# Operand sums of the down weights in items of twice the size, with one buffer, in a two-level Strassen-like FFN kernel

## The chip, the cores and the metric

The kernel runs on the 8 NeuronCores of one Trainium2 chip. Each core works on 2048 of the 16384 rows of x with all weights, and no core waits for another. The metric is the device time in microseconds of the slowest core. An execution's own time comes with its profile: the span from the first to the last instruction of the slowest core, and a little around it.

## The reference

The input is x, (4, 4096, 2048) in f32: 16384 rows of 2048. In short:

```
LN(v) = (v - mean(v)) / sqrt(var(v) + 1e-5)
attn(x)[t] = w0-weighted decaying prefix sum + w1[t] * decaying prefix sum (decay 1.0) + bias
x = x + LN(attn(LN(x)))
v = LN(x)
h = silu(v @ w_gate) * (v @ w_up)          # 2048 -> 8192
h = of each 4 neighbours keep the 2 of largest |h|, else 0
x = x + LN(h @ w_down)                     # 8192 -> 2048
```

## The kernel before

**Stages.** The attention part (two scans a row tile on VectorE, statistics on ScalarE) prepares 16 tiles of 128 rows. Its output y is stored to `yd` in DRAM; its normalised, transposed form stays on chip as `vT`. It overlaps the next stage, except for its first four tiles.

**Gate/up stage.** The 2048 rows form 4 groups g of 512, the 8192 inner columns 16 spans sp of 512. A unit is one pair (g, sp); there are 64, in the order of the table `BLOCKS`. A unit has four slots r = 0..3: in each, 32 matmuls of 128x512 make gate and up for 128 inner columns in two PSUM banks (three pairs of banks in turn), ScalarE writes `silu(gate)` to `sg`, and VectorE multiplies it with up into `h`. PE may begin slot q only when the product of slot q-3 is done. Behind slot 3, VectorE masks the unit's `h` (lines 790 to 810), and SP stores it to `hsd`. The weights `wpk` come from `gu` on the POOL queue, cast from f32 on the way; a span's four loads serve all groups of its block: one group in the first 5 units, then 2, 3 (units 15 to 29), 2 (units 30 to 39) and 4 (units 40 to 63).

**Down stage.** h @ w_down is done by blocks with one level of Strassen's method: 7 products M1 to M7 instead of 8, over pairs P of row groups, even and odd inner spans, and the two halves of the output columns. Its left operands are sums of four blocks of `h` (a11, a12, a21, a22), its right operands sums of four blocks of w_down (b11, b12, b21, b22). Both sets are made during the gate/up stage and kept in DRAM in bf16: `hcd` and `wdc`. The stage then has 2*7*4 = 56 pieces of 64 matmuls (line 662); a piece loads `pb` (2 MB, from `wdc`) and `pa` (1 MB, from `hcd`, or from `hsd` for M3 and M6), with five buffers each.

**The sums of w_down.** An item is one inner block of four. `load_wf(k)` (SP, line 428) brings 4 blocks of 1024 columns, 2 MB of f32, into one of two buffers `wf`; `sum_w(k)` (VectorE, lines 752 to 758, slot 1) makes five sums in the matching `wo`; `cast_w(k)` (ScalarE, slot 2, lines 974 and 977) copies the two plain operands and stores all seven, 1.75 MB, to `wdc` (line 981). `wo` lies on the same memory as the later blocks of `wf`: each buffer is loaded again when its store has landed. There are 32 items, at the units `W_UNIT` = 16, 17, 18, 20, 21, 23, ... 62.

**The sums of h.** An item is a pair P with two neighbouring spans of both its groups. `load_aw(n)` (SP, line 438) loads 2 MB from `hsd` to `aw`; `sum_a(n)` (VectorE, lines 764 to 771, slot 2) makes the sums; `store_aw(n)` (SP, lines 446 to 451) stores 2.5 MB to `hcd`. There are 16 items, at the units of `A_ITEMS` (17, 20, 23, 26, 29, 32, 35, 38, 41, 44, 48, 51, 55, 58, 63, and the last behind the stage).

**What sets the order.** Each engine runs one list of instructions with waits in it, made by Python loops over the 64 units. SP's list holds the stores of `h`, the loads `wf` and `aw` and the stores of `aw`, and later `pb` and `pa`; SP stops at the first that must wait. Its transfers form one queue of the 16 DMA engines; those of ScalarE (the `wdc` stores) form a second, the weights of POOL a third. A planner places the attention steps only, before unit 16.

Of the kernel before, what the change touches and what calls it, by code (L numbers as in the profile page):

```python
# [179 lines left out]
NWI = NCH // 2  # L180
W_UNIT = [16 + 46 * k // (NWI - 1) for k in range(NWI)]
# [33 lines left out]
def build_core():  # L215
# [3 lines left out]
    wd_d = nc.dram_tensor("wd", [NWI, 128, 4 * HD], F32, kind="ExternalInput").ap()  # L219
# [8 lines left out]
    hc_d = nc.dram_tensor("hcd", [NP, 5, 2 * NS, 128, 4 * G], BF16, kind="Internal").ap()  # L228
    hs_d = nc.dram_tensor("hsd", [NG, NSP, 128, 4 * G], BF16, kind="Internal").ap()
# [3 lines left out]
    with st:  # L233
# [60 lines left out]
        wf = [AA(f"wf{i}", 4 * HD, F32, R1 + 20480 * i) for i in range(2)]  # L294
        wo = [AA(f"wo{i}", PRODS * HD, BF16, R1 + 20480 * i + 6144) for i in range(2)]
# [40 lines left out]
        d_wf = [sem(f"d_wf{i}") for i in range(2)]  # L336
# [3 lines left out]
        d_ws = [sem(f"d_ws{i}") for i in range(2)]  # L340
# [53 lines left out]
        def _(y):  # L394
# [21 lines left out]
            def store_h(u):  # L416
                g, sp = UNITS[u]
                y.wait_ge(s_hs, u + 1)
                y.dma_start(out=hs_d[g, sp, :, :],
                            in_=h[u % 3][:, :]).then_inc(d_hs[u % 3], 16)  # L420

            def load_wf(k):

                if k == 0:
                    attention_done(y)
                elif k > 1:
                    y.wait_ge(d_ws[k % 2], 16 * (k // 2))
                y.dma_start(out=wf[k % 2][:, :],
                            in_=wd_d[k, :, :]).then_inc(d_wf[k % 2], 16)

            def load_aw(n):
# [5 lines left out]
                for a in range(2):  # L437
                    y.dma_start(out=aw[:, 8 * G * a:8 * G * (a + 1)]
                                .rearrange("p (s c) -> p s c", s=2),
                                in_=hs_d[2 * P + a, 2 * m:2 * m + 2, :, :]  # L440
                                .rearrange("s p c -> p s c")).then_inc(d_aw, 16)

            def store_aw(n):
                _, P, m = A_ITEMS[n]
                y.wait_ge(s_aw, 4 * n + 4)
                y.dma_start(out=hc_d[P, 0:3, m, :, :].rearrange("j p c -> p j c"),
                            in_=aw[:, 0:12 * G].rearrange("p (j c) -> p j c", j=3)
                            ).then_inc(d_as, 16)
                y.dma_start(out=hc_d[P, 3, m, :, :],
                            in_=aw[:, 16 * G:20 * G]).then_inc(d_as, 16)  # L450
                y.dma_start(out=hc_d[P, 4, m, :, :], in_=ax[:, :]).then_inc(d_as, 16)

            def load_pb(n):
# [15 lines left out]
            def load_pa(n):  # L469
# [10 lines left out]
                if p in COMB:  # L480
                    y.wait_ge(d_as, 48 * (max(A_NUM[P, 2 * sc], A_NUM[P, 2 * sc + 1]) + 1))
                    src = hc_d[P, COMB[p], 2 * sc:2 * sc + 2, :, :]
                elif p == M3:
                    src = hs_d[2 * P, 4 * sc:4 * sc + 4:2, :, :]
                else:
                    src = hs_d[2 * P + 1, 4 * sc + 1:4 * sc + 4:2, :, :]
                y.dma_start(out=pa[b].rearrange("p (s c) -> p s c", s=2),
                            in_=src.rearrange("s p c -> p s c")).then_inc(d_pa[b], 16)
# [5 lines left out]
            for u in range(NU):  # L494
                for r in range(4):
# [9 lines left out]
                    if r == 0 and u == W_UNIT[0] - 1:  # L505
                        load_wf(0)
                        load_wf(1)
                    if r == 1 and u + 1 in A_AT and u + 1 < NU:
                        load_aw(A_AT[u + 1])
                    if r == 2 and u - 1 in W_AT and W_AT[u - 1] + 2 < NWI:  # L510
                        load_wf(W_AT[u - 1] + 2)
                    if r == 3:
                        if u in A_AT and u < NU - 1:
# [10 lines left out]
            store_aw(A_AT[NU - 1])  # L524
# [165 lines left out]
        def _(v):  # L690
# [381 lines left out]
```

## Time and profile before

| what | us |
|---|---|
| three runs: lowest, median, highest | 2725.66, 2811.02, 3231.70 |
| the profiled execution's own time | 2719.84 |
| its span, slowest core (the cores: 2707.4 to 2718.3) | 2718.3 |
| PE busy | 2556.0 (94%) |
| VectorE busy | 1289.3 (47%) |
| ScalarE busy | 633.8 (23%) |

The profile is of one execution, on its slowest core. The span divides at 113.9 us (first gate/up matmul) and 1914.6 us (last of them). The mean granted clock of the matmul engine was between 0.993 and 0.995 of full speed on every core. A busy share says little by itself: whether a transfer or a sum matters is seen from who waited for whom, and from where PE stood idle.

### The profile page before, as it was taken

To read this page: it belongs to the slowest core of one execution; us is meant where nothing else is said; L and a number is where in the kernel's file an instruction comes from. 1 tells how busy PE (TensorE), PEld (TensorE's weight loads), DVE (VectorE), ACT (ScalarE), POOL (GpSimd) and SP (SyncE) were. 2 spreads that over 40 slices of the span, in tenths; PEclk is the share of its full clock that TensorE was granted. 3 is DMA by queue.
4 is the path that set the end of the run, shared out by engine and by line. 5 is a ranking of instruction groups with operands and counts; after the bars stand their busy time and mean duration, and the time that the engine had idled before them with its cause. 6 is when DMAs were issued, how large, how long until landed. Compare 5 with 4: busy or idle time off the path is not lost.

```text
span 2718.3 us, 30881 instructions; the slowest of 8 cores (2707.4 to 2718.3 us)
## 1 busy us (share of the span) xinstructions
PE 2556.0 (94%) x11793; PEld 1169.8 (43%) x12032; DVE 1289.3 (47%) x1394; ACT 633.8 (23%) x860; POOL 136.2 (5%) x261
## 2 busy tenths in 40 slices
PE   0499999999999999899999999999989999999998
PEld 0244444444444444344444444444434444444443
DVE  7999889354555444545465454554200124200135
ACT  5787776211111111111111111111000001200003
POOL 1011000000000000000000000000000000000001
PEclk9999999999999999999999999999999999999999
DMA  9899767669999999999997887966798668985566
GB/s 196 166 187 201 180 140 135 149 150 231 219 233 222 223 214 227 220 228 214 237 227 163 221 203 209 230 174 183 239 303 292 229 226 283 330 296 230 232 232 217
DMA packets 128496, 590.84 MB, mean 217 GB/s; under 512 B 10208, under 2 KB 10208, under 8 KB 110944
## 3 DMA queue, kind: packets, MB, share of 16 engines
q1 hardware_dynamic: 62160, 386.98, 43.0%
q0 software_dynamic: 37008, 143.15, 32.2%
q10 hardware_dynamic: 29184, 58.72, 9.4%
q8 instruction: 98, 1.61, 0.3%
q14 instruction: 46, 0.38, 0.1%
HBM read 531.67 MB, written 167.77 MB: 257 GB/s over the span
## 4 chain that ended last, share of the span: by engine, by line
PE 78%; DMA 15%; DVE 4%; issue 2%; ACT 1%; SPq 0%; POOL 0%; DVEq 0%; ACTq 0%; POOLq 0%
PE ps L635 28%; PE ps L632 26%; PE ps L662 24%; DMA aw<-hsd 7%; DMA hcd<-ax 5%; DMA yb<-yd 1%; DMA pa<-hcd 1%; DMA bb_s<-bb 1%; DMA out<-ch 1%; DVE S L717 0%; PE ps L610 0%; DMA xt<-x 0%; DVE S L724 0%; DVE S L728 0%; DVE xt L741 0%
## 5 line engine op out<-in xcount | busy, mean ns | idle before, releaser
L635 PE MATMUL ps<-vT,wpk 128*128 128x512 bf16 x4096 | 1555.8, 380 | 9.7 <-ACT vT L966 0.8
L632 PE MATMUL ps<-vT,wpk 128*128 128x512 bf16 x3929 | 1493.3, 380 | 16.8 <-DVE h L786 16.8
L662 PE MATMUL ps<-pb,pa 128*128 128x512 bf16 x3512 | 773.3, 380 | 18.6 <-DMA pa<-hcd 11.7
L632 PEld LDWEIGHTS ps<-vT,wpk 128*128 128x128 bf16 x4096 | 400.8, 98 | 503.3 <-issue 22.6
L635 PEld LDWEIGHTS ps<-vT,wpk 128*128 128x128 bf16 x4096 | 401.1, 98 | 483.2 <-issue 3.4
L662 PEld LDWEIGHTS ps<-pb,pa 128*128 128x128 bf16 x3584 | 351.0, 98 | 440.7 <-issue 19.7
L786 DVE TENSOR_TENSOR h<-sg,ps 128x512 bf16<-128x512 f32 x256 | 175.1, 685 | 650.5 <-ACT sg L997 646.3
L997 ACT ACTIVATE sg<-ps 128x512 f32<-128x512 f32 x256 | 152.4, 596 | 1237.1 <-PE ps L635 1200.4
L818 DVE TENSOR_TENSOR ch<-ch,ps 128x512 f32<-128x512 f32 x64 | 43.8, 684 | 398.3 <-ACT ch L1026 225.6
L559 POOL DMA_DIRECT2D wpk<-gu x208 | 110.0, 534 | 1668.8 <-PE ps L635 1595.2
L1026 ACT COPY ch<-ps 128x512 f32<-128x512 f32 x64 | 36.8, 588 | 366.5 <-PE ps L662 366.5
L610 PE MATMUL ps<-eye_s,vst 128*128 128x128 bf16 x256 | 20.1, 242 | 105.7 <-ACT vst L952 105.7
L810 DVE TENSOR_TENSOR h<-h,habs 128x2048 bf16<-128x2048 bf16 x64 | 78.4, 1225 | 7.0 <-DVE habs L807 0.5
L807 DVE TENSOR_TENSOR habs<-habs,t 128x2048 bf16<-128x2048 bf16 x64 | 78.4, 1225 | 6.7
L846 DVE SCALAR_TENSOR_TENSOR ch<-ch,rz,yb 128x1024 f32<-128x1024 f32 x32 | 39.6, 1280 | 71.7 <-DMA yb<-yd 71.7
L711 DVE TENSOR_TENSOR_SCAN S<-dvc,S 128x2048 f32<-128x2048 f32 x16 | 70.8, 4424 | 1.3
L717 DVE TENSOR_TENSOR_SCAN S<-dvc,u 128x2048 f32<-128x2048 f32 x16 | 70.7, 4418 | 0.2
L764 DVE TENSOR_TENSOR aw<-aw 128x2048 bf16<-128x2048 bf16 x16 | 19.5, 1221 | 100.1 <-DMA aw<-hsd 100.1
L610 PEld LDWEIGHTS ps<-eye_s,vst 128*128 128x128 bf16 x256 | 18.2, 109 | 109.2 <-issue 106.4
L820 DVE TENSOR_TENSOR ch<-ch,ps 128x512 f32<-128x512 f32 x32 | 21.9, 684 | 88.5 <-ACT ch L1026 88.5
L1013 ACT ACTIVATE ch<-ch,nbz 128x1024 f32<-128x1024 f32 x32 | 36.7, 1148 | 98.9 <-DVE ch L846 98.1
L590 POOL DMA_DIRECT2D out<-ch x30 | 15.8, 532 | 757.2 <-ACT ch L1013 755.4
(68 smaller groups left out, 1163.9 us busy)
## 6 DMA issues: line engine op xcount, KB each, us to landing
pb<-wdc SPq DMA_DIRECT2D x56, 2048.0 KB, 10.6
wpk<-gu POOLq DMA_DIRECT2D x208, 512.0 KB, 18.3
wf<-wd SPq DMA_DIRECT2D x32, 2048.0 KB, 19.8
wdc<-wo ACTq DMA_DIRECT2D x32, 1792.0 KB, 35.5
pa<-hcd SPq DMA_DIRECT2D x40, 1024.0 KB, 12.6
hsd<-h SPq DMA_DIRECT2D x64, 512.0 KB, 13.5
aw<-hsd SPq DMA_DIRECT2D x32, 1024.0 KB, 21.0
hcd<-aw SPq DMA_DIRECT2D x16, 1536.0 KB, 25.0
```

The lines of the kernel that those rows point to most:

```text
L559: p.dma_start(out=wpk[BUF[n]][:, q * HB:(q + 1) * HB], in_=gu_d[c, :, q * HB:(q + 1) * HB]).then_inc(d_wg[BUF[n]], 16)
L632: t.matmul(gp[q % 3], wp[:, 256 * k:256 * k + 128], mv, start=(k == 0), stop=(k == KT - 1), skip_group_check=True)
L635: mm = t.matmul(pp[q % 3], wp[:, 256 * k + 128:256 * k + 256], mv, start=(k == 0), stop=(k == KT - 1), skip_group_check=True)
L662: mm = t.matmul(bank[i], pa[n % NPB][:, c * G + rt * 128:c * G + rt * 128 + 128], pb[n % NPB][:, c * HD + q * 512:c * HD + q * 512 + 512], ...
L711: v.tensor_tensor_scan(S0[:, :], dvc[:, 0:1].broadcast_to([128, D]), S0[:, :], 0.0, ALU.mult, ALU.add).then_inc(s_att, 1)
L717: v.tensor_tensor_scan(S1[:, :], dvc[:, 1:2].broadcast_to([128, D]), u_[:, :], 0.0, ALU.mult, ALU.add).then_inc(s_att, 1)
L786: v.tensor_tensor(hb[:, r * G:(r + 1) * G], sg[q % 2][:, :], pp[q % 3], ALU.mult).then_inc(s_h, 1)
L807: v.tensor_tensor(h3, h3, t1[:, :].unsqueeze(1).broadcast_to([128, 4, G]), ALU.is_ge).then_inc(s_msk, 1)
L810: v.tensor_tensor(hb[:, :], hb[:, :], habs[:, :], ALU.mult).then_inc(s_hs, 1)
L818: v.tensor_tensor(c, c, bank[i], ALU.add).then_inc(s_za, 1)
L846: v.scalar_tensor_tensor(zc, zc, rz[:, i:i + 1], yb[yi][:, c * HD:(c + 1) * HD], ALU.mult, ALU.add).then_inc(s_o, 1)
L997: s.activation(sg[q % 2][:, :], gp[q % 3], AF.Silu).then_inc(s_silu, 1)
```

## The change

- An item of w_down is now two inner blocks of four: 4 blocks of 2048 columns, 4 MB of f32, seven results, 3.5 MB. There are 16 items, at every third unit: 16, 19, ... 61. The host lays out `wd` accordingly.
- There is one buffer `wf` with `wo` on its later part, 40 KB per partition as the two before. `load_wf(k)` waits for the store of item k-1, and is issued two units behind item k-1 instead of one unit behind item k-2.
- The first two sums stand in slot 1, the other three in slot 2, the casts in slot 3. The rows of a `wdc` store are 4 KB instead of 2.
- `hsd` and `hcd` hold the data of two spans side by side in one row of 8 KB; `aw` and `pa` loads read one row where they read two.
- The `aw` item of unit 63 is stored in slot 3 of that unit, ahead of the last `h` store, not behind it.

The diff without the new layouts of `wd` on the host, the semaphores' declarations, and the final wait of ScalarE:

```diff
@@ -177,8 +177,8 @@
-NWI = NCH // 2
-W_UNIT = [16 + 46 * k // (NWI - 1) for k in range(NWI)]
+NWI = NCH // 4
+W_UNIT = [16 + 3 * k for k in range(NWI)]
 W_AT = {u: k for k, u in enumerate(W_UNIT)}
@@ -225,8 +225,8 @@
     wdc_d = nc.dram_tensor("wdc", [PRODS, NS, 128, 8 * HD], BF16, kind="Internal").ap()
-    hc_d = nc.dram_tensor("hcd", [NP, 5, 2 * NS, 128, 4 * G], BF16, kind="Internal").ap()
-    hs_d = nc.dram_tensor("hsd", [NG, NSP, 128, 4 * G], BF16, kind="Internal").ap()
+    hc_d = nc.dram_tensor("hcd", [NP, 5, NS, 128, 8 * G], BF16, kind="Internal").ap()
+    hs_d = nc.dram_tensor("hsd", [NG, 2 * NS, 128, 8 * G], BF16, kind="Internal").ap()
     y_d = nc.dram_tensor("yd", [R, D], F32, kind="Internal").ap()
@@ -291,8 +291,8 @@
-        wf = [AA(f"wf{i}", 4 * HD, F32, R1 + 20480 * i) for i in range(2)]
-        wo = [AA(f"wo{i}", PRODS * HD, BF16, R1 + 20480 * i + 6144) for i in range(2)]
+        wf = AA("wf", 8 * HD, F32, R1)
+        wo = AA("wo", PRODS * 2 * HD, BF16, R1 + 12288)
         aw = AA("aw", 5 * 4 * G, BF16, R1 + 40960)
@@ -416,17 +416,16 @@
                 y.wait_ge(s_hs, u + 1)
-                y.dma_start(out=hs_d[g, sp, :, :],
+                y.dma_start(out=hs_d[g, sp // 2, :, 4 * G * (sp % 2):4 * G * (sp % 2 + 1)],
                             in_=h[u % 3][:, :]).then_inc(d_hs[u % 3], 16)
                     attention_done(y)
-                elif k > 1:
-                    y.wait_ge(d_ws[k % 2], 16 * (k // 2))
-                y.dma_start(out=wf[k % 2][:, :],
-                            in_=wd_d[k, :, :]).then_inc(d_wf[k % 2], 16)
+                else:
+                    y.wait_ge(d_ws, 16 * k)
+                y.dma_start(out=wf[:, :], in_=wd_d[k, :, :]).then_inc(d_wf, 16)
@@ -435,20 +434,19 @@
                 for a in range(2):
-                    y.dma_start(out=aw[:, 8 * G * a:8 * G * (a + 1)]
-                                .rearrange("p (s c) -> p s c", s=2),
-                                in_=hs_d[2 * P + a, 2 * m:2 * m + 2, :, :]
-                                .rearrange("s p c -> p s c")).then_inc(d_aw, 16)
+                    y.dma_start(out=aw[:, 8 * G * a:8 * G * (a + 1)],
+                                in_=hs_d[2 * P + a, m, :, :]).then_inc(d_aw, 16)
                 y.wait_ge(s_aw, 4 * n + 4)
-                y.dma_start(out=hc_d[P, 0:3, m, :, :].rearrange("j p c -> p j c"),
+                o = slice(4 * G * (m % 2), 4 * G * (m % 2 + 1))
+                y.dma_start(out=hc_d[P, 0:3, m // 2, :, o].rearrange("j p c -> p j c"),
                             in_=aw[:, 0:12 * G].rearrange("p (j c) -> p j c", j=3)
                             ).then_inc(d_as, 16)
-                y.dma_start(out=hc_d[P, 3, m, :, :],
+                y.dma_start(out=hc_d[P, 3, m // 2, :, o],
                             in_=aw[:, 16 * G:20 * G]).then_inc(d_as, 16)
-                y.dma_start(out=hc_d[P, 4, m, :, :], in_=ax[:, :]).then_inc(d_as, 16)
+                y.dma_start(out=hc_d[P, 4, m // 2, :, o], in_=ax[:, :]).then_inc(d_as, 16)
@@ -461,8 +459,7 @@
                 if n < NS:
-                    for i in range(2):
-                        y.wait_ge(d_ws[i], 16 * 4 * (sc + 1))
+                    y.wait_ge(d_ws, 16 * 4 * (sc + 1))
                 y.dma_start(out=pb[b][:, :],
@@ -479,13 +476,14 @@
                     y.wait_ge(d_as, 48 * (max(A_NUM[P, 2 * sc], A_NUM[P, 2 * sc + 1]) + 1))
-                    src = hc_d[P, COMB[p], 2 * sc:2 * sc + 2, :, :]
-                elif p == M3:
-                    src = hs_d[2 * P, 4 * sc:4 * sc + 4:2, :, :]
+                    y.dma_start(out=pa[b][:, :],
+                                in_=hc_d[P, COMB[p], sc, :, :]).then_inc(d_pa[b], 16)
                 else:
-                    src = hs_d[2 * P + 1, 4 * sc + 1:4 * sc + 4:2, :, :]
-                y.dma_start(out=pa[b].rearrange("p (s c) -> p s c", s=2),
-                            in_=src.rearrange("s p c -> p s c")).then_inc(d_pa[b], 16)
+                    a = 0 if p == M3 else 1
+                    y.dma_start(out=pa[b].rearrange("p (s c) -> p s c", s=2),
+                                in_=hs_d[2 * P + a, 2 * sc:2 * sc + 2, :,
+                                         4 * G * a:4 * G * (a + 1)]
+                                .rearrange("s p c -> p s c")).then_inc(d_pa[b], 16)
@@ -504,13 +502,12 @@
                         load_wf(0)
-                        load_wf(1)
                     if r == 1 and u + 1 in A_AT and u + 1 < NU:
                         load_aw(A_AT[u + 1])
-                    if r == 2 and u - 1 in W_AT and W_AT[u - 1] + 2 < NWI:
-                        load_wf(W_AT[u - 1] + 2)
+                    if r == 2 and u - 2 in W_AT and W_AT[u - 2] + 1 < NWI:
+                        load_wf(W_AT[u - 2] + 1)
                     if r == 3:
-                        if u in A_AT and u < NU - 1:
+                        if u in A_AT:
                             store_aw(A_AT[u])
@@ -521,7 +518,6 @@
             store_h(NU - 1)
-            store_aw(A_AT[NU - 1])
             load_pa(3)
@@ -744,18 +740,22 @@
-            def sum_w(k):
-
-                v.wait_ge(d_wf[k % 2], 16 * (k // 2 + 1))
-                b22, b11, b12, b21 = (wf[k % 2][:, j * HD:(j + 1) * HD] for j in range(4))
-                o = {p: wo[k % 2][:, j * HD:(j + 1) * HD] for p, j in WSLOT.items()}
-                v.tensor_tensor(o[M7], b21, b22, ALU.add)
-                v.tensor_tensor(o[M4], b21, b11, ALU.subtract).then_inc(s_wv, 1)
+            wb = [wf[:, j * 2 * HD:(j + 1) * 2 * HD] for j in range(4)]
+            b22, b11, b12, b21 = wb
+            wj = {p: wo[:, j * 2 * HD:(j + 1) * 2 * HD] for p, j in WSLOT.items()}
+
+            def sum_w0(k):
+
+                v.wait_ge(d_wf, 16 * (k + 1))
+                v.tensor_tensor(wj[M7], b21, b22, ALU.add)
+                v.tensor_tensor(wj[M4], b21, b11, ALU.subtract).then_inc(s_wv, 1)
+
+            def sum_w1(k):
                 v.wait_ge(s_wv, 3 * k + 1)
-                v.tensor_tensor(o[M3], b12, b22, ALU.subtract)
-                v.tensor_tensor(o[M6], b11, b12, ALU.add).then_inc(s_wv, 1)
+                v.tensor_tensor(wj[M3], b12, b22, ALU.subtract)
+                v.tensor_tensor(wj[M6], b11, b12, ALU.add).then_inc(s_wv, 1)
                 v.wait_ge(s_wv, 3 * k + 2)
-                v.tensor_tensor(o[M1], b11, b22, ALU.add).then_inc(s_wv, 1)
+                v.tensor_tensor(wj[M1], b11, b22, ALU.add).then_inc(s_wv, 1)
@@ -777,7 +777,9 @@
                     if r == 1 and u in W_AT:
-                        sum_w(W_AT[u])
+                        sum_w0(W_AT[u])
+                    if r == 2 and u in W_AT:
+                        sum_w1(W_AT[u])
                     if r == 2 and u in A_AT:
@@ -970,18 +972,17 @@
                 s.wait_ge(s_wv, 3 * k + 3)
-                f, o = wf[k % 2], wo[k % 2]
-                s.copy(o[:, WSLOT[M2] * HD:(WSLOT[M2] + 1) * HD],
-                       f[:, HD:2 * HD]).then_inc(s_wb, 1)
+                s.copy(wo[:, WSLOT[M2] * 2 * HD:(WSLOT[M2] + 1) * 2 * HD],
+                       wf[:, 2 * HD:4 * HD]).then_inc(s_wb, 1)
                 s.wait_ge(s_wb, k + 1)
-                s.copy(o[:, WSLOT[M5] * HD:(WSLOT[M5] + 1) * HD],
-                       f[:, 0:HD]).then_inc(s_wa, 1)
-                m, kk = k // 4, k % 8
+                s.copy(wo[:, WSLOT[M5] * 2 * HD:(WSLOT[M5] + 1) * 2 * HD],
+                       wf[:, 0:2 * HD]).then_inc(s_wa, 1)
                 s.wait_ge(s_wa, k + 1)
-                s.dma_start(out=wdc_d[:, m // 2, :, kk * HD:(kk + 1) * HD]
+                kk = 2 * (k % 4)
+                s.dma_start(out=wdc_d[:, k // 4, :, kk * HD:(kk + 2) * HD]
                             .rearrange("j p c -> p j c"),
-                            in_=o.rearrange("p (j c) -> p j c", j=PRODS)
-                            ).then_inc(d_ws[k % 2], 16)
+                            in_=wo.rearrange("p (j c) -> p j c", j=PRODS)
+                            ).then_inc(d_ws, 16)
@@ -989,7 +990,7 @@
                     attn(i, step)
-                if q % 4 == 2 and q // 4 in W_AT:
+                if q % 4 == 3 and q // 4 in W_AT:
                     cast_w(W_AT[q // 4])
```

How this moves instructions is seen in the lists of the engines. SP, one round in the middle of the stage, from `aw` loads to the next (hsd<-h is the store of `h`, hcd<-aw and hcd<-ax those of the `aw` item, wf<-wd the load for w_down's sums). Before:

```order
L438 DMA aw<-hsd 128x2x2048 x2
L428 DMA wf_75<-wd 128x4096
L419 DMA hsd<-h_65 128x2048
L446 DMA hcd<-aw 128x3x2048
L449 DMA hcd<-aw 128x2048
L451 DMA hcd<-ax 128x2048
L419 DMA hsd<-h_66 128x2048
L428 DMA wf_76<-wd 128x4096
L419 DMA hsd<-h_64 128x2048
L438 DMA aw<-hsd 128x2x2048 x2
```

After:

```order
L437 DMA aw<-hsd 128x4096 x2
L419 DMA hsd<-h_65 128x2048
L444 DMA hcd<-aw 128x3x2048
L447 DMA hcd<-aw 128x2048
L449 DMA hcd<-ax 128x2048
L419 DMA hsd<-h_66 128x2048
L428 DMA wf<-wd 128x8192
L419 DMA hsd<-h_64 128x2048
L437 DMA aw<-hsd 128x4096 x2
```

Of two `wf` loads in a round one is left, of twice the size, in the place behind the `aw` stores.

VectorE, in a unit with a `wd` item, from the first product of `h` to the fourth, after the change (before, five sums of 1024 columns stood between the first and the second product):

```order
L788 TENSOR_TENSOR h_65<-sg_72,ps 128x512
L750 TENSOR_TENSOR wo<-wf 128x2048
L751 TENSOR_TENSOR wo<-wf 128x2048
L788 TENSOR_TENSOR h_65<-sg_73,ps 128x512
L755 TENSOR_TENSOR wo<-wf 128x2048
L756 TENSOR_TENSOR wo<-wf 128x2048
L758 TENSOR_TENSOR wo<-wf 128x2048
L788 TENSOR_TENSOR h_65<-sg_72,ps 128x512
L788 TENSOR_TENSOR h_65<-sg_73,ps 128x512
```

The sums now stand between three products instead of two.

SP at the end of the stage, from the `h` store of unit 62 to the final `aw` load. Before:

```order
L419 DMA hsd<-h_66 128x2048
L466 DMA pb_88<-wdc 128x8192
L487 DMA pa_83<-hcd 128x2x2048
L419 DMA hsd<-h_64 128x2048
L446 DMA hcd<-aw 128x3x2048
L449 DMA hcd<-aw 128x2048
L451 DMA hcd<-ax 128x2048
L487 DMA pa_84<-hcd 128x2x2048
L466 DMA pb_89<-wdc 128x8192
L466 DMA pb_90<-wdc 128x8192
L487 DMA pa_85<-hcd 128x2x2048
L438 DMA aw<-hsd 128x2x2048 x2
```

After:

```order
L419 DMA hsd<-h_66 128x2048
L444 DMA hcd<-aw 128x3x2048
L447 DMA hcd<-aw 128x2048
L449 DMA hcd<-ax 128x2048
L463 DMA pb_86<-wdc 128x8192
L479 DMA pa_81<-hcd 128x4096
L419 DMA hsd<-h_64 128x2048
L479 DMA pa_82<-hcd 128x4096
L463 DMA pb_87<-wdc 128x8192
L463 DMA pb_88<-wdc 128x8192
L479 DMA pa_83<-hcd 128x4096
L437 DMA aw<-hsd 128x4096 x2
```

The three stores of the `aw` item of unit 63 moved ahead of `pb` and `pa` of the third piece and of the last `h` store.

## Rows read from the trace of the kernel before

**Rows 1.** The page's first part: busy us (share of the span) and number of instructions

```profile
PE 2556.0 (94%) x11793; PEld 1169.8 (43%) x12032; DVE 1289.3 (47%) x1394; ACT 633.8 (23%) x860; POOL 136.2 (5%) x261
```

**Rows 2.** Waits of PE: engine, tile, line <- who ended it: us, times, longest

```profile
PE ps L610 <- ACT vst L952: 105.7, 4, 50.9
PE ps L632 <- DVE h L786: 16.8, 3, 10.3
PE ps L662 <- DMA pa<-hcd: 11.7, 1, 11.7
```

**Rows 3.** Timeline, PE: start, us, instruction, [idle before it <- who ended it]

```profile
1136.73 0.59 PE L632 MATMUL ps<-vT,wpk 128*128 128x512 bf16 x1 [10.30 <-DVE h L786]
...
1311.90 0.58 PE L632 MATMUL ps<-vT,wpk 128*128 128x512 bf16 x1 [5.24 <-DVE h L786]
```

**Rows 4.** Windows behind the three stops: length, busy us; granted clock, DMA share, GB/s

```profile
1136.70:1147.00 10.30, 10.05 (x35) 4.15 (x37) 9.57 (x13) 1.00 (x2) 0.00 (x0) 0.74 1.03 231
...
1311.90:1320.00 8.10, 8.10 (x28) 3.20 (x29) 7.47 (x11) 0.55 (x1) 0.00 (x0) 0.74 1.00 320
1995.80:2006.00 10.20, 10.15 (x40) 4.37 (x42) 0.00 (x0) 0.00 (x0) 0.00 (x0) 0.85 0.98 312
```

**Rows 5.** Timeline, VectorE: first sum of a late `aw` item, the product behind the five

```profile
1129.64 1.22 DVE L764 TENSOR_TENSOR aw<-aw 128x2048 bf16<-128x2048 bf16 x1 [22.39 <-DMA aw<-hsd]
...
1135.90 1.28 DVE L786 TENSOR_TENSOR h<-sg,ps 128x512 bf16<-128x512 f32 x2
```

**Rows 6.** Timeline, SP's queue: issue, us of issuing, transfer

```profile
961.62 0.32 SPq L419 DMA_DIRECT2D hsd<-h  x1
...
989.25 0.32 SPq L419 DMA_DIRECT2D hsd<-h  x1
...
1078.10 0.33 SPq L428 DMA_DIRECT2D wf<-wd  x1
```

**Rows 7.** Chain of waits: start, us, what (a DMA from issue to landing)

```profile
1038.41 42.34 DMA hcd<-ax
...
1081.41 48.14 DMA aw<-hsd
```

**Rows 8.** Tile `wdc`, the one store issued at 1025.9: us to landing

```profile
DMA to landing us min/median/max: 52.1/52.1/52.1
```

**Rows 9.** DMA from 960 to 1240: queues (packets, MB, share), issues (KB, median landing)

```profile
q0 software_dynamic: 5190, 18.91, 47.4%
q1 hardware_dynamic: 5917, 31.70, 38.6%
q10 hardware_dynamic: 5732, 11.54, 16.2%
...
wdc<-wo ACTq DMA_DIRECT2D x7, 1792.0 KB, 52.8
wf<-wd SPq DMA_DIRECT2D x6, 2048.0 KB, 22.7
```

**Rows 10.** Groups, 0 to 560 and whole `wo`: busy us or min/median/max ns, mean ns

```profile
L752 DVE TENSOR_TENSOR wo<-wf x32: 1217/1218/1225, 575.4 to 1868.2; 128x1024 bf16<-128x1024 f32 x32
...
L728 DVE TENSOR_TENSOR S<-S,S 128x2048 f32<-128x2048 f32 x16 | 36.6, 2290 | 1.1
...
L894 ACT ACTIVATE junk<-xt 128x2048 bf16<-128x2048 f32 x16 | 30.5, 1908 | 17.2 <-DMA xt<-x 16.8 <-issue 0.2
```

**Rows 11.** DMA from 640 to 960, issues: KB each, median us to landing

```profile
wdc<-wo ACTq DMA_DIRECT2D x7, 1792.0 KB, 39.4
```

**Rows 12.** DMA from 1440 to 1900, issues

```profile
wdc<-wo ACTq DMA_DIRECT2D x11, 1792.0 KB, 17.8
wf<-wd SPq DMA_DIRECT2D x9, 2048.0 KB, 16.5
```

**Rows 13.** Timeline, VectorE, the last sum of the `aw` item of unit 63

```profile
1907.78 1.23 DVE L771 TENSOR_TENSOR aw<-aw 128x2048 bf16<-128x2048 bf16 x1
```

**Rows 14.** Chain of waits at the end of the stage

```profile
1924.65 11.84 DMA hcd<-ax
...
1940.21 27.99 DMA aw<-hsd
```

More of the change, by code:

```diff
@@ L218, in build_core @@
     gu_d = nc.dram_tensor("gu", [NCH, 128, KT * 256], F32, kind="ExternalInput").ap()
-    wd_d = nc.dram_tensor("wd", [NWI, 128, 4 * HD], F32, kind="ExternalInput").ap()
+    wd_d = nc.dram_tensor("wd", [NWI, 128, 8 * HD], F32, kind="ExternalInput").ap()
     w0b_d = nc.dram_tensor("w0b", [128, D], F32, kind="ExternalInput").ap()
@@ L335, in build_core @@
         d_hs = [sem(f"d_hs{i}") for i in range(3)]
-        d_wf = [sem(f"d_wf{i}") for i in range(2)]
+        d_wf = sem("d_wf")
         s_wv = sem("s_wv")
@@ L339, in build_core @@
         s_wb = sem("s_wb")
-        d_ws = [sem(f"d_ws{i}") for i in range(2)]
+        d_ws = sem("d_ws")
         d_aw = sem("d_aw")
@@ L1014, in finish @@
                                  bias=nbz[:, i:i + 1]).then_inc(s_oa, 1)
-            for i in range(2):
-                s.wait_ge(d_ws[i], 16 * NWI // 2)
+            s.wait_ge(d_ws, 16 * NWI)
             for P in range(NP):
@@ L1040 @@
     wu = wu.transpose(1, 3, 0, 2).reshape(NCH, D, 128)
-    wdn = np.asarray(L0_ffn_w_down, np.float32).reshape(NSP // 2, 2, 128, 4, D)
-    wdn = wdn.transpose(0, 3, 2, 1, 4).reshape(NWI, 128, 4, HD)
-    wdn = np.ascontiguousarray(wdn[:, :, [3, 0, 1, 2]]).reshape(NWI, 128, 4 * HD)
+    wdn = np.asarray(L0_ffn_w_down, np.float32).reshape(NSP // 2, 2, 128, 2, 2, 2, HD)
+    wdn = wdn.transpose(0, 3, 2, 1, 5, 4, 6).reshape(NWI, 128, 4, 2 * HD)
+    wdn = np.ascontiguousarray(wdn[:, :, [3, 0, 1, 2]]).reshape(NWI, 128, 8 * HD)
     wgt = wg.reshape(NCH, KT, 128, 128).transpose(0, 2, 1, 3)
```

## The prediction

> **What bounds the kernel now.** The page's first rows come first: the matmul engine is busy 2556.0 of 2718.3 us, VectorE 47% [rows 1]. A change of transfers can give back idle time of PE and little else. The chain of waits names DMAs second, but most of those run beside matmuls; what they cost is only where PE stood idle at their end. So the second view is the waits of PE alone [rows 2]. The 105.7 us are the attention stage ahead of the first product, which the change leaves alone. Behind it PE waits 16.8 us in three stops for VectorE's `h`, and 11.7 us once for a load of `pa`.
>
> The third view is PE in order of time [rows 3]: the two long stops for `h` are 10.30 us, ending at 1136.7, and 5.24 us, ending at 1311.9; the one for `pa` ends at 1995.8. At each the clock falls to its lower level (1.2 of 2.4 GHz) for some us: the granted clock averages 0.74 over the 10.3 us behind the first stop, 0.74 over 8.1 us behind the second, 0.85 over 10.2 us at the third [rows 4]. That costs 0.26*10.3 = 2.7, 0.26*8.1 = 2.1 and 0.15*10.2 = 1.5 us more. So the stops in the gate/up stage cost 16.8+4.8 = **21.6 us**, the one in the down stage 11.7+1.5 = **13.2 us**.
>
> Why those for `h`: VectorE stood 22.39 us at the first sum of an operand item of `h`, for the item's load [rows 5]. PE stood only 10.30, so 12.1 us of such a wait are free: three pairs of PSUM banks hold it. SP's queue shows why the load was late. The `wf` load at 1078.10 [rows 6] stood at the head of SP until the `wdc` store issued at 1025.9, 52.1 us to landing [rows 8], had freed its buffer. Behind it stood the `aw` loads, issued at 1081 with 2 MB ahead of them in the same queue; the second took 48.14 us [rows 7]. In this stretch the DMA engines have no slack: the three queues' shares add up to 102%, gate/up weights alone 47.4% [rows 9].
>
> **The change, part by part.** Times count from c, the end of the first `h` product of a unit that has a `wd` item; units are 989.25-961.62 = 27.63 us apart [rows 6].
>
> *VectorE.* Five sums of 1024 columns at 1.22 us become five of 2048, at 2.29 as another f32 sum of 2048 columns [rows 10], half as often: 32*5*1.22 = 195 us become 16*5*2.29 = 183, all beside matmuls. Products come 6.9 us apart (27.63/4), so the last three sums end at c+6.9+6.9 = c+13.8, and the third product, ready at c+13.1, is 0.7 us late, far inside the 12.1. In units 55 and 58 the five sums of an `aw` item (6.4 us, [rows 5]) follow in the same place: 7 us late, still inside. Price 0. *ScalarE.* The two casts become two copies of 2048 columns at 1.91 us [rows 10], moved one product later, and end at c+17.6, ahead of the SiLU at c+19.4. Free.
>
> *The `h` operands.* The `aw` loads keep their bytes, in rows twice as long; the spacing is what changes. Every `wd` item to unit 43 stands one unit ahead of an `aw` item. SP still has a `wf` load ahead of the `h` store and the `aw` loads, but what it waits for, the `wdc` store, has landed by c+79 (below), before their turn at c+82.9. An `aw` load issued at c+82.9 behind a `wf` load that lands at c+101 (below) needs 2 MB at SP's 3.4 us per MB (38.6% of 280 us for 31.70 MB, [rows 9]) = 7, and about 13 with the weights' queue beside it: c+114. VectorE wants it in the next unit, at c+82.9+27.6+6.9 = c+117.4, and 12.1 more are free. It fits: the three stops go, **-21.6**. What is late next is the `wf` load itself.
>
> *The `wd` items.* Two buffers become one. The round is: sums and casts 17.6 us, store S, load L, and the sums again 82.9 us after the last. How late may the load be? The wait begins 6.9 us sooner than at an `aw` item, but 5*2.29+1.3 = 12.8 us of work must follow up to the end of the third product (1.28 for two products, [rows 5]) instead of 6.4+0.6 = 7.0: 12.1+6.9-5.8 = **13.2 us**. PE stands where 17.6+S+L > 96, that is S+L > 78.5, or where the load, whose turn in SP comes at c+54.7, lands after c+96.
>
> S: half the bytes take 52.8 us in the full stretch, 39.4 before it, 17.8 after [rows 9, 11, 12]. Bounds for twice the bytes: the same time (as many rows, each twice as long) and twice. The ACT queue takes 16.2% of 280 us for 7 stores [rows 9], 6.5 us each; the rest is others' turns, and several of the seven were issued while another was in flight, which one buffer rules out. I take 48 us in the full stretch, and 52.8+6.5 = 59 as the worse side. L: half takes 22.7 us there [rows 9]; bounds are its own time, 4.19*3.4 = 14.3, and twice, 45. I take 20 once it is at the head. Ahead of it in SP's queue are the stores of the `aw` item, issued when its sums end, at c+27.6+6.9+6.4 = c+41; the last takes 42.34 us to landing now [rows 7], with one `wd` store beside it instead of two some 38: c+79. An `h` store of 0.5 MB comes between, 2 us. So the load lands at c+101 (S = 48 ends at c+66, or at c+79 when the sums began 13 late, and decides little). Lateness 101-82.9 = 18, less 13.2: PE stands 5 us and loses 2 to the clock, as behind the stop of 5.24: **7 us an item**. That holds where weights come without a gap, for the items of units 34, 37 and 40. Up to unit 31 they come once in three units and end before the load begins, which then needs its 14.3 us from about c+76: c+90, free. Behind unit 40 the medians are 17.8 and 16.5 [rows 12], doubled 68.6 < 78.5: free. Together **+21**.
>
> The Trainium skill (DMA: Bandwidth & Descriptors, Queues, rings and completion order) has each DMA engine go round the queues packet by packet. By it S would hardly grow, as the number of packets stays, and the sum would be that of the lower S; no row here shows a store of longer packets.
>
> *The end.* The last but one `aw` item ends its sums at 1907.78+1.23 = 1909.0 [rows 13], but its last store goes out at 1924.65 and lands 11.84 us later, and only then the final `aw` load can go: 1940.21, 27.99 us [rows 14]. Its sums and a `pa` load follow, for which PE waits from 1995.8-11.7 = 1984.1. Now that item is stored at 1909; what holds SP is the last `h` store, which leaves at 1923 as before. With some 3 us for its landing and the issues between, the final `aw` load goes out at 1928, 12 us sooner. Little of the stop stays, and no lower clock: I take **-12.5** of 13.2. Moved behind the new store are `pb` and `pa` of the third piece; PE is then still in its last unit and has two pieces before that one: free. `pa` loads from combined `h` move the same bytes: 0.
>
> **The sum.** The profiled execution took 2719.84 us: 2719.84-21.6-12.5+21 = **2707**. It lies below the lowest of the three runs shown (2725.66) and 3% below their median, 2811.02; the forecast is in its terms. Under 2% is about what a measurement of this kernel can't tell from no change.
>
> **The rivals.** *Loads come early enough.* If the `aw` stores land by c+74 in the full stretch, the `wf` load lands by c+96 and no item stops PE: 2707-21 = 2686. For it: PE's stops thin the weights out, and fewer stores overlap. Against: [rows 9] has no gap.
>
> *The one buffer gates.* Store and load follow each other where one ran beside the other's. With S = 59 and L = 22.7+7.2 = 30 the first item is late by 17.6+59+30-82.9 = 23.7, and PE stands 10.5; from then on the round starts 13.2 late and PE stands 23.7: 10.5+2*23.7+3*2.7 = 66, total 2751. With L = 45 it is 25.5+2*38.7+8 = 111, total 2796: slower by 2.8%. With both doubled (S+L = 151) three items stand over 70 us each: over 2900. It decides from S+L = 78.5 on, and from S = 65 on SP stands at the `wf` load again with the `aw` loads behind it. The Trainium skill (Trainium Kernel Development and Optimization, Best Practices) says to double-buffer so that DMA overlaps compute; by that the change would be slower, as here. Against: 83 us are a long round, and the store has no more rows than before.
>
> *The end does not get shorter*, since `pb`, `pa` and `h` now stand together ahead of the final `aw` load: 2707+12.5 = 2719.
>
> **How the numbers follow.** Forecast 0.45; early loads 0.25; the buffer gates 0.14, of which 0.11 over 2%; the end stays 0.10; 0.06 lies outside all of these. The range goes from 2680 (2686 less the scatter of the cores) to 2775. Even with every stop named gone the kernel comes to 2685, so faster by 2% has 0.02; slower by 2% 0.11+0.02 = 0.13; the same 0.85.
>
> **What would show it.** PE's waits for `h` near 1136 and 1311 gone, VectorE's waits for `aw` too; new idle time of VectorE at the first sum of `wo`, for DMA `wf`, in units 34, 37, 40, about 18 us each, with PE stops of some 5 us; `wdc` stores of 40 to 60 us; no PE wait for `pa` near 1984. Wrong if VectorE waits for `wf` up to unit 31 too (the gate), if PE waits for `wpk`, or if stores take twice as long.

## The result and the profile after

The changed kernel took **2878.69 us** (median of five runs, 2837.41 to 3204.00); the kernel before, measured beside it, 2725.66 (2722.36 to 3231.70). In some runs of both sets the cores of a die show a lower granted clock than the others and take longer; the ratio leaves these out: **1.0425, from 1.040 to 1.045**. The change is slower by 4%, outside the range given and on the other side.

The profiled execution's span is 2835.9 us, 117.6 more than before. The page's first part and the waits of PE (line waited for: us, times, longest), to be laid beside [rows 1, 2]:

```profile
PE 2586.1 (91%) x12032; PEld 1173.1 (41%) x12032; DVE 1275.8 (45%) x1314; ACT 626.8 (22%) x828; POOL 136.1 (5%) x261
```

```profile
PE ps L606 <- ACT vst L954: 107.6, 6, 51.3
PE ps L628 <- DVE h L788: 86.0, 10, 23.3
PE ps L658 <- ACT ch L1026: 23.2, 1, 23.2
PE ps L658 <- DMA pa<-hcd: 11.0, 1, 11.0
PE ps L628 <- DMA wpk<-gu: 8.7, 3, 4.3
```

VectorE's busy time fell and no engine became a bound; PE stands. Stops for `h` rose from 16.8 to 86.0 (+69.2); four of the ten are long, 16.2 to 23.3 us each, and make 76.4 of it. The down stage has a new stop of 23.2 for `ch` (before, 3.2: +20.0). Weights stop PE for 8.7, the attention stage for 1.9 more, and `pa` for 0.7 less: together 99.1. The other 18.5, found by subtraction, are put down to work at the lower clock level. PE's busy time agrees: it rose by 30.1 us, and some 12 of these come from matmul records that are missing before (11793 of 12032). Two stretches of PE behind a stop show the lower clock, worth 0.12*20.52 = 2.5 us and 0.08*17.05 = 1.4 (length, busy us (count), granted clock, DMA share, GB/s):

```profile
783.98:804.50 20.52, 20.52 (x84) 0.88 0.44 69
888.45:905.50 17.05, 17.05 (x73) 0.92 0.31 41
```

One round, in order of time, on ScalarE's, SP's, VectorE's and PE's lists (start, us, instruction, [idle before it <- who ended it]):

```profile
794.68 0.37 ACTq L982 DMA_DIRECT2D wdc<-wo  x1
...
822.04 0.32 SPq L419 DMA_DIRECT2D hsd<-h  x1
866.75 0.33 SPq L428 DMA_DIRECT2D wf<-wd  x1
868.95 0.88 SPq L437 DMA_DIRECT2D aw<-hsd  x2
...
883.21 2.29 DVE L750 TENSOR_TENSOR wo<-wf 128x2048 bf16<-128x2048 f32 x1 [32.89 <-DMA wf<-wd]
...
888.45 0.58 PE L628 MATMUL ps<-vT,wpk 128*128 128x512 bf16 x1 [19.02 <-DVE h L788]
```

The store of `wdc` goes out at 794.68 and takes, by its own row,

```profile
DMA to landing us min/median/max: 72.0/72.0/72.0
```

so it lands at 866.7, and at that moment SP, which stood since 822, issues the `wf` load. That one is quick (16.4 us), and VectorE takes it up at once, having stood 32.89 us. This is the gate of the one buffer: store and load in a row, nothing between them. The same pattern shows at the eight items of units 19 to 40, where VectorE stood 14.6 to 37.2 us each; with two short waits later (3.3 and 0.4) its waits for `wf` come to 207.9 us, in ten. Waits for `aw` are gone from the stage.

Why does the store take 72 us? The DMA engines from 640 to 960 (busy tenths and GB/s in 40 slices; queues with packets, MB, share; issues with count, KB, median us to landing), beside [rows 11]:

```profile
DMA  9999823999999999990599999999899049999999
GB/s 158 233 306 282 280 94 42 181 172 167 162 159 157 166 163 236 307 383 6 61 183 164 164 161 158 153 156 158 217 332 388 8 65 148 156 206 240 226 299 300
...
q1 hardware_dynamic: 5183, 34.71, 40.7%
q0 software_dynamic: 4086, 14.85, 36.7%
q10 hardware_dynamic: 2736, 11.01, 15.1%
...
wf<-wd SPq DMA_DIRECT2D x3, 4096.0 KB, 17.7
wdc<-wo ACTq DMA_DIRECT2D x3, 3584.0 KB, 67.6
```

The two first rows are to be read together: where the upper shows 9 for many slices, the lower stands near 160 GB/s. The engines are full and move little. Only just behind a PE stop are they empty for a slice (0 with 6 GB/s, 0 with 8). So less is moved in a full slice than before, where full engines moved about 224 GB/s (below), and the question is why.

### The profile page after: what moved, and what is told of

It is laid out like the page before. It is cut to its first block, busy times and chain, and to the rows that moved or that the text cites. A ratio compares the mean times of both kernels' runs of the same rounds, so it can differ in the third digit from the quotient of the medians.

```text
span 2835.9 us, 30860 instructions; the slowest of 8 cores (2801.5 to 2835.9 us)
## 1 busy us (share of the span) xinstructions
PE 2586.1 (91%) x12032; PEld 1173.1 (41%) x12032; DVE 1275.8 (45%) x1314; ACT 626.8 (22%) x828; POOL 136.1 (5%) x261
## 4 chain that ended last, share of the span: by engine, by line
PE 56%; DMA 19%; DVE 8%; another core or an unknown queue 7%; ACT 4%; issue 4%; SPq 0%; POOL 0%; DVEq 0%; ACTq 0%; POOLq 0%
PE ps L658 21%; PE ps L628 18%; PE ps L631 18%; DMA wf<-wd 7%; DMA yb<-yd 4%; DMA wdc<-wo 3%; DMA xt<-x 2%; DMA wpk<-gu 1%; ACT junk L898 1%; DMA aw<-hsd 1%; DVE S L713 1%; DMA pa<-hcd 1%; DVE wo L751 1%; DVE S L724 1%
## 5 line engine op out<-in xcount | busy, mean ns | idle before, releaser
L628 PE MATMUL ps<-vT,wpk 128*128 128x512 bf16 x4096 | 1562.7, 382 | 96.3 <-DVE h L788 86.0
L631 PE MATMUL ps<-vT,wpk 128*128 128x512 bf16 x4096 | 1562.4, 381 | 0.0
L658 PE MATMUL ps<-pb,pa 128*128 128x512 bf16 x3584 | 779.6, 381 | 34.2 <-ACT ch L1026 23.2
L750 DVE TENSOR_TENSOR wo<-wf 128x2048 bf16<-128x2048 f32 x16 | 36.6, 2289 | 207.9 <-DMA wf<-wd 207.9
L606 PE MATMUL ps<-eye_s,vst 128*128 128x128 bf16 x256 | 20.1, 241 | 107.7 <-ACT vst L954 107.6
L975 ACT CAST wo<-wf 128x2048 bf16<-128x2048 f32 x16 | 30.4, 1898 | 203.5 <-DVE wo L758 203.5
L1014 ACT ACTIVATE ch<-ch,nbz 128x1024 f32<-128x1024 f32 x32 | 36.7, 1148 | 117.6 <-DVE ch L848 116.8
## 6 DMA issues: line engine op xcount, KB each, us to landing
pb<-wdc SPq DMA_DIRECT2D x56, 2048.0 KB, 10.1
wpk<-gu POOLq DMA_DIRECT2D x208, 512.0 KB, 22.3
wf<-wd SPq DMA_DIRECT2D x16, 4096.0 KB, 21.5
```

What stands on the lines that cost most here:

```text
L628: t.matmul(gp[q % 3], wp[:, 256 * k:256 * k + 128], mv, start=(k == 0), stop=(k == KT - 1), skip_group_check=True)
L631: mm = t.matmul(pp[q % 3], wp[:, 256 * k + 128:256 * k + 256], mv, start=(k == 0), stop=(k == KT - 1), skip_group_check=True)
L658: mm = t.matmul(bank[i], pa[n % NPB][:, c * G + rt * 128:c * G + rt * 128 + 128], pb[n % NPB][:, c * HD + q * 512:c * HD + q * 512 + 512], ...
```

## Experiments

**Parts of the change.** The first four ask which part costs: the size of the items, the layout of `h` in DRAM, or the early store.

`e1_old_layout` is the changed kernel with `hsd` and `hcd` laid out as before; `e2_layout_only` the kernel before with only this layout changed:

```diff
-    hc_d = nc.dram_tensor("hcd", [NP, 5, 2 * NS, 128, 4 * G], ...
-    hs_d = nc.dram_tensor("hsd", [NG, NSP, 128, 4 * G], ...
+    hc_d = nc.dram_tensor("hcd", [NP, 5, NS, 128, 8 * G], ...
+    hs_d = nc.dram_tensor("hsd", [NG, 2 * NS, 128, 8 * G], ...
```

> The changed kernel with the DRAM layout of masked h and of its sums as before (each span's 4 KB rows contiguous), the large w_down items, the one buffer and the early store kept. Theory A (the new layout writes 4 KB halves of 8 KB rows, which makes every write slower, 350 to 430 ns a packet where it was 171, and so stretches the wdc stores to 68 to 72 us from unit 19 on): the wdc stores fall to 40 to 50 us, VectorE waits for wf in units 34, 37, 40 only, the time to about 2710. Theory B (one buffer and a store of twice the bytes are enough): stores stay at 55 to 72 us, the time stays within 20 us of the changed kernel's, about 2820. In the down stage both let the stop of 23 us for ScalarE near 2490 go if it comes of the 8 KB rows of pa (theory D), and keep it if not.

> The kernel before with only the new layout of masked h and of its sums. Theory A: the stores of 1.8 MB and of the h sums grow by a quarter or more, the VectorE waits for aw grow beyond 22 us, the time goes up by 30 to 80 us. Theory B: time as before within 10 us in the gate/up stage. Theory D (the loads of pa in 8 KB packets take a larger turn in each DMA engine and slow the yb loads from 29 to 36 us): a stop of 10 to 23 us of PE for ScalarE near the start of the second pair, +10 to +20 us by itself. Against D: the stop stays at 3 us.

Measured: e1 **1.017** (1.0153 to 1.0188), e2 **1.0324** (1.0299 to 1.035). Both parts cost, and the layout alone, which I had priced at 0, costs more. The time of e1 lies between those of its two theories (about 2710, about 2820): 1.017 times 2719.84 is 2766. Of e1, DMA from 640 to 960, and PE's waits:

```profile
q1 hardware_dynamic: 6578, 39.40, 41.0%
q0 software_dynamic: 3859, 14.01, 29.3%
q10 hardware_dynamic: 2736, 11.01, 18.4%
...
wf<-wd SPq DMA_DIRECT2D x3, 4096.0 KB, 22.7
wdc<-wo ACTq DMA_DIRECT2D x3, 3584.0 KB, 53.9
```

```profile
PE ps L628 <- DVE h L788: 69.9, 8, 17.1
PE ps L658 <- DMA pa<-hcd: 9.3, 1, 9.3
PE ps L658 <- ACT ch L1026: 7.1, 1, 7.1
```

With the old layout the store takes 53.9 where it took 67.6, and still stops PE eight times. Of e2, PE's waits and the same stretch of DMA:

```profile
PE ps L632 <- DVE h L786: 36.5, 5, 12.0
PE ps L632 <- DMA wpk<-gu: 28.2, 5, 10.9
PE ps L662 <- ACT ch L1026: 26.9, 2, 26.7
PE ps L662 <- DMA pa<-hcd: 15.8, 1, 15.8
```

```profile
DMA packets 17080, 67.24 MB, mean 210 GB/s; under 512 B 1171, under 2 KB 1171, under 8 KB 15116
...
q1 hardware_dynamic: 6099, 38.17, 46.3%
q0 software_dynamic: 4146, 15.12, 36.4%
q10 hardware_dynamic: 6816, 13.70, 20.4%
```

The bytes of each transfer are those of the kernel before, but all land later, the `wdc` stores after 55.7 us where it was 39.4: 210 GB/s at a summed share of 103.5% (the small queues' 0.4 with it) is 203 GB/s of a full engine set, against 225 at 100.4%, 224, before. The new stop for `ch` came with the layout too, 26.9 here and 7.1 in e1.

`e3_early_store` is the kernel before with the `aw` item of unit 63 stored ahead of the last `h` store:

```diff
-                        if u in A_AT and u < NU - 1:
+                        if u in A_AT:
                             store_aw(A_AT[u])
...
-            store_aw(A_AT[NU - 1])
```

> The kernel before with only the early store of the aw item of unit 63. My forecast had -12.5 us. What the changed kernel's trace suggests (the last h store stands behind 3 MB of pb and pa in SP's queue, lands 12 us later, and holds the final aw load): the stop for pa keeps 7 to 11 us, the time changes by 0 to -5 us. Rival: with less delay in the stage ahead the stop goes, -10 to -13 us.

Its two lowest runs took 2731.77 and 2728.52; the lowest of the kernel before, on the same chip, took 2731.96. No difference can be told from so few. The stop for `pa` is 0.7 to 9.5 us over the cores, where it was 10.1 to 11.8: some of it goes, not all.

`e4_2kb_rows` is the changed kernel with each store of `wdc` in two, of 2 KB rows: twice the packets for the same bytes.

```diff
+                for e in range(2):
+                    s.dma_start(out=wdc_d[:, k // 4, :, (kk + e) * HD:(kk + e + 1) * HD]
```

> The changed kernel with each wdc store cut into two DMAs of 2 KB rows, so twice as many packets of half the size. Theory C (4 KB packets of the store are what is slow): the stores, both parts together, take no longer than 50 us and the time falls by 40 us or more. Theory A and B: the packets were never the point; if the queues take turns by packet, two times 56 turns an engine take longer than 56, so the stores grow to 70 to 100 us and the time rises by 20 to 100 us.

Measured **1.0484** (1.045 to 1.0518). A half store took up to 88.2 us to landing, against 72.0 for a whole one. Packets of 4 KB were thus not what made the store slow. The rise of 20 to 100 us that the other theories expected is hardly seen: from 1.0425 to 1.0484, some 16 us.

**Row distance.** All that was slow wrote part of a longer row: after the change `h` and its sums go out as 4 KB pieces at a distance of 8 KB, and `wdc` in pieces of 4 KB (before, of 2) at 16 KB. Three of the next runs keep every transfer's bytes and order and move the rows apart (with them also where each tensor, and each of the seven products in `wdc`, begins; that was not tried apart from the rows). `e5_hc_only` is the kernel before with the new rows of `hcd` alone (`hc_d` in the diff of e2). `e7_padded_h` is e2 with 2 KB of unused space behind each 8 KB row. `e8_all_padded` is the changed kernel with this and the same behind each 16 KB row of `wdc`. `e9_before_pad_w` is the kernel before with the last alone, one size:

```diff
-    wdc_d = nc.dram_tensor("wdc", [PRODS, NS, 128, 8 * HD], ...
+    wdc_d = nc.dram_tensor("wdc", [PRODS, NS, 128, 8 * HD + 1024], ...
```

> The kernel before with the new row layout for the sums of h (hcd) alone; masked h (hsd) as before. With the whole layout, packets of 4 KB on SP's queue took 341 us/1000 in the full stretch where they took 215, and the kernel 3.2% more. Theory A1 (the stores of the h sums do it, 40 MB in halves of 8 KB rows): this kernel takes most of it, +60 to +90 us, and the stop for ScalarE at the start of the second pair shows as well, since the pa loads are those of 8 KB rows. Theory A2 (the h stores do it): +0 to +20 us in the gate/up stage.

> The kernel before with the new row layout of masked h and its sums (as in the layout-only run, +3.2%), but each 8 KB row followed by 2 KB that nothing writes or reads, so rows start 10 KB apart. Theory P (the 128 written pieces start at a power-of-two distance and fall on part of the memory's channels): packets of 4 KB on SP's queue fall back to about 215 ns, and the time in the gate/up stage to within 10 us of before. Rival Q (pieces of 4 KB that don't follow each other are slow at any distance): packets stay near 340 ns and the time near +80 us. The stop of 26.7 us for ScalarE in the down stage should stay under both if it is the 8 KB packets of pa.

> The changed kernel with 2 KB of padding behind each row in DRAM of masked h, of its sums and of wdc (rows 10 and 18 KB apart). Theory P: packets of the wdc store fall from 288 ns towards the 159 ns of the undisturbed ones, stores from 68 to 72 us to 40 to 50, VectorE's waits for wf at units 22 to 31 fall from 32 to under 13 us, and the time to 2700 to 2740, near the original forecast. Rival Q: nothing moves by more than 15 us, about 2830.

> The kernel before with only the padding of the wdc rows (18 KB apart instead of 16). Theory P: the stretches in which 2 KB packets of the store took 330 ns (near 658 and 740) go, the stores in the full stretch fall from 52.8 to about 40 us, the aw loads behind them are in time, and the time falls by 10 to 25 us. Rival Q: no change, within 5 us.

Measured: e5 1.0178 (1.009 to 1.0266), e7 **1.0061** (1.0004 to 1.0118), e8 **0.997** (0.9919 to 1.0021), e9 **0.9876** (0.9797 to 0.9954). The padding takes back 2.6 of e2's 3.2%, and all of the change's 4.25%. In e7 the stops for `h` fall to 4.4 us and those for weights to 8.3 (36.5 and 28.2 in e2), but the one for `ch` stays, 20.4 where the kernel before has 3.2, about what e7 still loses (0.6% are 17 us). e5 lies between its two theories (+60 to +90 us, +0 to +20): the rows of `hcd` alone cost about 1.8 of the 3.2%; those of `hsd` were not run alone. e9 gains more than the 10 to 25 us expected, 34 by the ratio; its interval is wide but lies below 1. Of e8, DMA from 640 to 960:

```profile
DMA  9972499999986509999999690799999986339999
GB/s 291 328 251 79 175 308 168 149 250 214 315 291 232 200 29 385 197 135 221 229 307 268 207 323 1 285 266 137 194 237 234 320 297 224 110 142 325 175 139 247
...
q1 hardware_dynamic: 5841, 40.57, 38.5%
q0 software_dynamic: 4267, 15.57, 33.3%
q10 hardware_dynamic: 3648, 14.68, 12.7%
...
wdc<-wo ACTq DMA_DIRECT2D x4, 3584.0 KB, 13.6
wf<-wd SPq DMA_DIRECT2D x3, 4096.0 KB, 27.1
```

and all its waits of PE but those of the attention stage's first tiles:

```profile
PE ps L658 <- ACT ch L1026: 24.4, 2, 24.2
PE ps L658 <- DMA pa<-hcd: 7.6, 1, 7.6
PE ps L631 <- ACT vT L968: 0.8, 1, 0.8
```

The store falls from 67.6 to **13.6** us, where 40 to 50 had been expected (24.5 from 960 to 1320), and the one buffer no longer stops PE anywhere, on any core. Of a `wdc` packet (share*16*320 us over packets) 283 ns become 178. GB/s of a full engine set from 640 to 960, each as mean GB/s over summed shares:

| kernel | layout of `h` | rows of `wdc` | GB/s / share |
|---|---|---|---|
| before | old | 16 KB | 225 / 1.004 = 224 |
| e1 | old | 16 KB | 202 / 0.890 = 227 |
| e2 | 8 KB rows | 16 KB | 210 / 1.035 = 203 |
| after | 8 KB rows | 16 KB | 190 / 0.928 = 205 |
| e7 | 10 KB rows | 16 KB | 230 / 1.021 = 225 |
| e9 | old | 18 KB | 225 / 0.907 = 248 |
| f2 (below) | old | 18 KB | 223 / 0.895 = 249 |
| e8 | 10 KB rows | 18 KB | 222 / 0.849 = 261 |

The size of an item hardly shows in it (before and e1, e9 and f2); the row distance moves it both ways. e9 shows that the kernel before paid as well: with the padding its stops for `h` are gone.

```profile
PE ps L662 <- DMA pa<-hcd: 11.5, 1, 11.5
PE ps L662 <- ACT ch L1026: 5.1, 1, 5.1
```

The stop in the down stage is another matter: e8 keeps it. PE needs the bank that ScalarE copies to `ch`; the copy waits for the output round before it. That round's chain in the changed kernel (start, us, what):

```profile
2407.03 37.31 DMA yb<-yd
...
2444.44 1.30 DVE ch L848
...
2445.82 1.15 ACT ch L1014
...
2449.76 35.54 DMA yb<-yd
```

Each round is a `yb` load on POOL's queue, 36 us to landing. Over the cores this stop is 9.8 to 23.6 us in after, 10.8 to 26.9 in e2, 9.5 to 26.1 in e4, 6.0 to 22.4 in e5, 16.6 to 23.4 in e7, 20.1 to 24.4 in e8, all with `pa` loads of 8 KB rows; it is at most 8.9 in the seven kernels (before, e1, e3, e9, f1, f2, f3) whose `pa` loads have 4 KB rows. That the layout of `hcd` decides is shown: e5 changes nothing else, and f2 differs from e8 in the layout of `h` alone (5.4 where e8 has 24.4 on the slowest core). In this stage `hcd` is almost only read, by the `pa` loads. That `yb` gets its turn on an engine less often beside packets of 8 KB fits, but was not tried by itself.

**Together.** `f2_large_padw_oldlayout` is e1 with the padding of e9: large items, old layout of `h`. `f3_small_padw_early` is e9 with e3's early store. `f1_small_padw_end` is f3 with `pb` and `pa` of the third piece issued ahead of that store, not behind it:

```diff
                     if r == 3:
+                        if u == NU - 1:
+                            load_pb(2)
+                            load_pa(2)
                         if u in A_AT:
                             store_aw(A_AT[u])
...
-            load_pb(2)
-            load_pa(2)
             store_h(NU - 1)
```

> The changed kernel with the DRAM layout of masked h and its sums as before, and 2 KB of padding behind each wdc row. It differs from the all-padded run (ratio 0.997) in the layout of h alone. Theory D (pa loads in 8 KB packets take larger turns and slow the yb loads): the stop of 24.2 us for ScalarE in the down stage falls to 3 to 9 us, the time to 2690 to 2703 where that run had 2717. Against D: the stop stays above 15 us. In the gate/up stage no stop longer than 1 us under either.

> The same as the run before, but with pb and pa of the third piece behind the early store, as the change has it. Theory E: the h store takes 10 us or more to land, the final aw load goes out no more than 4 us sooner, the stop for pa stays at 7 to 11 us, the time within 5 us of the kernel without the early store. Rival: same as the other order.

> The kernel before with padded wdc rows, and the aw item of unit 63 stored in slot 3 of that unit, but with pb and pa of the third piece issued ahead of that store, as before the change, and not behind it. My forecast for the early store was -12.5 us; in the changed kernel the stop for pa stayed at 11.0. Theory E (the last h store stood behind 3 MB of pb and pa in SP's queue and landed 12 us late): here the h store lands in under 4 us, the final aw load goes out 10 to 12 us sooner, the stop for pa (11.5 us) falls to 0 to 3 us, the time by 8 to 13 us against the same kernel without the early store (ratio 0.9876). Rival: the loads before it are held by the DMA engines' own pace; the stop stays above 7 us.

Measured: f2 **0.9888** (0.9861 to 0.9914), f3 **0.9885** (0.9841 to 0.9929), f1 **0.9872** (0.9839 to 0.9904). All intervals lie below 1, so all beat both kernels, and none can be told from e9 by its ratio: with the padding, the size of the items and the single buffer are worth nothing either way. f2 also shows that the padding of `wdc` is enough by itself: e1, the same kernel without it, has stores of 53.9 us from 640 to 960 and eight stops for `h`; f2 has stores of 15.5 and no such stop on any core. SP at the end of the stage, in f3 and in f1:

```profile
1903.57 0.32 SPq L419 DMA_DIRECT2D hsd<-h  x1
1904.04 1.17 SPq L487 DMA_DIRECT2D pa<-hcd  x1
...
1914.76 1.20 SPq L438 DMA_DIRECT2D aw<-hsd  x2
```

```profile
1903.54 0.32 SPq L419 DMA_DIRECT2D hsd<-h  x1
...
1908.19 1.39 SPq L438 DMA_DIRECT2D aw<-hsd  x2
```

The final `aw` load waits for the last `h` store. In f3, as in the changed kernel, 3 MB of `pb` and `pa` are in the queue ahead of that store, and the load goes out 11.2 us behind its issue; in f1 they have gone before, and it is 4.7. The stop for `pa` is 7.7 to 10.3 us over the cores in f3, 10.5 to 11.7 in e9 and **2.5 to 4.8** in f1, near the 0 to 3 expected. The 8 to 13 us of time that were expected with it did not come. The medians of the two dies' core spans are 2693.8 and 2695.3 in e9, 2687.8 and 2692.8 in f1, on another chip; on the slowest core 3.8 come back as a longer stop for `ch` (8.9 after 5.1).

## Why the prediction was wrong

**S, the store, is the step that failed.** S is the time of a `wdc` store, L that of the `wf` load behind it. I took 48 us for S in the full stretch, less than my own lower bound of 52.8, 59 as the worse side, and less before that stretch. From 960 to 1320 it measured 57.7 with L = 21.5, S+L = 79.2, about my worse side and just beyond the 78.5 of the prediction. From 640 to 960, where I had looked for no stop, it was 67.6+17.7 = 85.3. The rival in which the one buffer gates, with a chance of 0.14, is what happened. Its mechanism was right, but its time (2751 at S = 59) was 86 us too short. It had 57.9 of stops for `h` at three items, where they came to 86.0 and VectorE stood at eight items. It had 8 for the clock, where 18.5 came on top of what the kernel before loses, and nothing of the stops for `ch` (23.2), for weights (8.7) and for `pa` (11.0, which it took as gone).

**"Up to unit 31 free" failed.** I let the `wf` load begin at c+76 there and take 14.3 us. It began when the store landed, at c+17.6+67.6 = c+85.2, and took 17.7: c+103, where c+96 was the limit. Even with the old layout (e1) the store took 53.9 from 640 to 960, where 39.4 had been measured at half the size. Both 67.6 and 53.9 lie within my bounds, the same and twice; I priced this stretch as if the lower bound held. By the turn rule of the Trainium skill (DMA: Bandwidth & Descriptors, Queues, rings and completion order), named in the prediction, S would hardly have grown; e1 grew by 14.5 us with as many packets, so the trace does not agree with it as a forecast of time. In e8, with padding, the store is shorter than the 39.4.

**The layout at 0 failed, twice.** "The same bytes" was true and priced nothing: rows laid side by side made every store land later (e2, from 640 to 960: `wdc` 55.7 after 39.4, `h` 27.3 after 17.9; +3.2% alone), and `pa` loads of 8 KB rows brought the stop of 23.2 at `ch`. No row of the kernel before showed a store of part rows at 8 KB distance, so this should have been bounded and not set to 0; the 16 KB rows of `wdc` were there to be seen.

**-12.5 at the end failed.** The stop went from 11.7 to 11.0. I called the moved `pb` and `pa` free since PE did not need them yet, but they delayed the last `h` store in the queue. That is the third rival. With them moved away (f1) 3.9 of the stop is left on the slowest core; whether the time falls with it is not shown, as part comes back as a stop for `ch` and the ratios of f1, f3 and e9 can't be told apart.

**What held.** The waits for `aw` went, as priced (-21.6 for their stops), but the stops for `wf` took their place. The tolerance of 13.2 us measured 32.89-19.02 = 13.9, and 13.9 at four others. L, taken as 20, was 16.4 to 22.3 at six of the eight items, 31.5 and 43.3 at the other two. The longer sums and casts cost nothing. The named sign of the gate, VectorE waiting for `wf` up to unit 31 too, is what the trace shows.

Without the layout, the large items in one buffer, with the early store, cost 1.7% (e1); the layout alone costs 3.2% (e2): together a little more than the 4.25% of both. What stays open is why part rows at these distances are slow, and whether `yb` is held up by turns.

## To carry to other kernels

A layout in DRAM is a cost of its own, even with equal bytes: before merging rows, look for slices where DMA is full and GB/s is low, and try a padded row first. With one buffer, set sums + store + load against the round for every stretch, with the store's time as it will be at its worst, and ask of each moved load what stands behind it in its queue, not only who needs it.

## What the hardware showed unasked

Writes of 2 or 4 KB pieces of rows that begin 8 or 16 KB apart were slow with all eight cores at it. 2 KB of padding a row took a `wdc` packet of 4 KB from 283 to 178 ns (after, e8) or, with the padding of `wdc` alone, from 344 to 206 (e1, f2), and one of 2 KB from 152 to 116 (21.2 and 16.1% of 16*320 us over 7128 and 7123 packets; before, e9). The kernel before gained 1.2% by it (e9), more than the change had hoped for. The Trainium skill (DMA: Bandwidth & Descriptors, Latency and other measured facts) tells of copies at row distances of a large power of two, at full rate for 512 KiB and at half for 4 MiB, and restored by 4 KiB of padding. The remedy agrees with e8, e9 and f2. The distance does not: 8 and 16 KB were enough here, with eight cores that write parts of rows.
